# Bf16 parts of the normalised rows kept from the first expert block instead of made in the gather, with a new order of that block

## What was changed

In the first block each pair's normalised rows are now also cast to a bf16 high part (`high`, ScalarE), subtracted (`rest`, GpSimd), cast again (`middle`) and subtracted again (`low`), into a buffer `keep` that stays. The ring of normalised rows has 8 buffers instead of 4, and a buffer is free once `low` is done. The calls of the block on four engines are listed one by one in a new order, in place of loops. The gather reads the kept parts: it no longer normalises or splits, its loops are written out, and it has 4 result banks and 3 one-hot buffers instead of 2 and 2. Later, `first_out`, `put` and `gl` of the later blocks lie in the memory of `keep`.

```diff
+        keep = sb("keep", [P, 3, B * DM])
+        x_hi, x_mid, x_low = (keep[:, i].bitcast(BF16).rearrange("p (b c d) -> p b c d", b=B, c=2) for i in range(3))
...
-            XF = 4
+            XF = 8
...
@@ first block, GpSimd
+                def rest(n):
+                    pool.wait_ge(hi_ready, n + 1)
+                    pool.wait_ge(tp_ready, n + 1)
+                    nc.gpsimd.tensor_tensor(xf[:, n % XF], xf[:, n % XF], part_of(x_hi, n), ALU.subtract).then_inc(rest_ready, 1)
+
+                def low(n):
+                    pool.wait_ge(mid_ready, n + 1)
+                    nc.gpsimd.tensor_tensor(part_of(x_low, n), xf[:, n % XF], part_of(x_mid, n), ALU.subtract).then_inc(low_ready, 1)
...
-                for g in range(1, G4):
-                    residual(g)
...
+                residual(9)
+                rest(0)
+                rest(1)
+                residual(10)
+                rest(2)
...
@@ first block, ScalarE
+                def high(n):
+                    act.wait_ge(xf_ready, n + 1)
+                    nc.scalar.activation(part_of(x_hi, n), xf[:, n % XF], ACT.Copy).then_inc(hi_ready, 1)
+
+                def middle(n):
+                    act.wait_ge(rest_ready, n + 1)
+                    nc.scalar.activation(part_of(x_mid, n), xf[:, n % XF], ACT.Copy).then_inc(mid_ready, 1)
...
-                for n in range(PAIRS):
-                    g = group_of(n)
-                    turned(n)
...
-                    if n % 3 == 1 and n // 3 < EARLY:
-                        for h in range(FH):
-                            gelu(n // 3, h)
...
+                high(0)
+                scaled(6)
+                scaled(7)
+                turned(0)
+                inverse_x(1)
+                gelu(0, 0)
+                scaled(8)
+                turned(1)
...
@@ first block, VectorE
                     if n >= XF:
-                        dve.wait_ge(tp_ready, n - XF + 1)
+                        dve.wait_ge(low_ready, n - XF + 1)
...
+                norm(15)
+                products(5)
+                products(6)
+                counts()
+                shifted()
+                products(7)
+                scores_out()
...
@@ first block, TensorE
+                gate_up(0, 0)
+                gate_up(0, 1)
+                turn(1)
+                logits(0)
...
+                gate_up(5, 1)
+                logits(13)
+                logits(14)
+                logits(15)
+                gate_up(6, 0)
...
@@ gather
+    IP, XP, HOT = 2, 4, 3
+    AHEAD = 3
...
-                pe.wait_ge(low_ready, n + 1)
                 for h in range(2):
-                    parts = x_hi[:, bass.ds(n, 1), h, :], x_lo[:, par, 0, h, :], x_lo[:, par, 1, h, :]
-                    for i, part in enumerate(parts):
-                        mm = nc.tensor.matmul(xp[:, par], part, hot[:, par, h, :], start=(h + i == 0), stop=(h + i == 3))
+                    for i, part in enumerate(x_parts):
+                        mm = nc.tensor.matmul(xp[:, n % XP], part[:, n, h, :], hot[:, n % HOT, h, :],
+                                              start=(h + i == 0), stop=(h + i == 3))
...
+            for n in range(AHEAD):
+                index_copy(n)
+            for n in range(B):
+                if n + AHEAD < B:
+                    index_copy(n + AHEAD)
                 act.wait_ge(xp_ready, n + 1)
-                nc.scalar.activation(XG[:, :, bass.ds(n, 1), :], xp[:, par].rearrange("p (e c) -> p e c", e=E), ACT.Copy
+                nc.scalar.activation(XG[:, :, n, :], xp[:, n % XP].rearrange("p (e c) -> p e c", e=E), ACT.Copy
                                      ).then_inc(xp_free, 1)
```

More of the change, by code:

```diff
@@ L1013, in tiles_of, with part_of @@
                 return slice(CH * STARTS[g], CH * STARTS[g + 1])
+            def part_of(part, n):
+                return part[:, 2 * n:2 * n + 2].rearrange("p b c d -> p (b c) d")
             def hT(n):
@@ L1049, in _ @@
                                             base=-E * n, pattern=[[-1, E]], channel_multiplier=1).then_inc(masks_ready, 1)
-                for g in range(1, G4):
-                    residual(g)
[L1052 to L1056, removed]
+                residual(2)
+                residual(3)
+                residual(4)
+                residual(5)
+                residual(6)
+                residual(7)
+                residual(8)
+                residual(9)
[3 more added lines that the diff above has]
+                rest(2)
+                rest(3)
+                low(0)
+                low(1)
+                rest(4)
+                low(2)
+                residual(11)
+                residual(12)
+                rest(5)
+                residual(13)
+                low(3)
+                residual(14)
+                residual(15)
+                rest(6)
+                rest(7)
+                low(4)
+                low(5)
+                low(6)
+                rest(8)
+                rest(9)
+                low(7)
+                rest(10)
+                rest(11)
+                low(8)
+                rest(12)
+                rest(13)
+                rest(14)
+                low(9)
+                low(10)
+                low(11)
+                low(12)
+                low(13)
+                low(14)
+                rest(15)
+                expand_weights()
+                low(15)
+                pool.wait_ge(low_ready, PAIRS)
             @block.scalar
@@ L1104, in _ @@
                 inverse_o(1)
-                scaled(STARTS[1])
-                scaled(STARTS[1] + 1)
+                scaled(2)
+                scaled(3)
+                scaled(4)
+                scaled(5)
                 inverse_x(0)
-                for n in range(STARTS[1] + 2, STARTS[2]):
-                    scaled(n)
-                for n in range(PAIRS):
-                    g = group_of(n)
-                    turned(n)
[L1113 to L1129, removed]
-                    if n % 3 == 1 and n // 3 < EARLY:
-                        for h in range(FH):
-                            gelu(n // 3, h)
-                    if n and n % 3 == 0:
-                        evacuate(n // 3 - 1)
@@ L1135, in _ @@
-                take_logits(1)
[L1136 to L1144, removed]
+                inverse_o(2)
+                high(0)
+                scaled(6)
@@ new lines, in _ @@
+                scaled(7)
[4 more added lines that the diff above has]
+                turned(1)
+                scaled(9)
+                scaled(10)
+                turned(2)
+                gelu(0, 1)
+                high(1)
+                high(2)
+                middle(0)
+                turned(3)
+                high(3)
+                gelu(1, 0)
+                turned(4)
+                nc.scalar.preload_act_table_set(LOG_EXP)
@@ new lines, in _ @@
+                inverse_o(3)
+                evacuate(0)
+                scaled(11)
+                high(4)
+                inverse_x(2)
+                middle(1)
+                middle(2)
+                gelu(1, 1)
+                turned(5)
+                high(5)
+                scaled(12)
+                turned(6)
+                scaled(13)
+                middle(3)
+                scaled(14)
+                gelu(2, 0)
+                gelu(2, 1)
+                scaled(15)
+                turned(7)
@@ new lines, in _ @@
+                turned(8)
+                evacuate(1)
+                high(6)
+                take_logits(0)
+                middle(4)
+                high(7)
+                turned(9)
+                gelu(3, 0)
+                nc.scalar.preload_act_table_set(LOG_EXP)
+                inverse_x(3)
+                gelu(3, 1)
+                evacuate(2)
+                turned(10)
+                middle(5)
+                middle(6)
+                high(8)
+                gelu(4, 0)
@@ new lines, in _ @@
+                turned(11)
+                middle(7)
+                evacuate(3)
+                high(9)
+                turned(12)
+                middle(8)
+                high(10)
+                gelu(4, 1)
+                middle(9)
+                turned(13)
+                high(11)
+                turned(14)
+                evacuate(4)
+                gelu(5, 0)
+                middle(10)
+                turned(15)
+                middle(11)
+                gelu(5, 1)
+                high(12)
@@ new lines, in _ @@
+                high(13)
+                middle(12)
+                gelu(6, 0)
+                take_logits(1)
+                gelu(6, 1)
+                evacuate(5)
+                middle(13)
+                gelu(7, 0)
+                nc.scalar.preload_act_table_set(LOG_EXP)
+                exponents()
+                gelu(7, 1)
+                evacuate(6)
+                gelu(8, 0)
+                high(14)
+                gelu(8, 1)
+                high(15)
+                middle(14)
```

(215 more changed lines are left out.)

174 lines of the change are left out of this document (66 added, 108 removed).

## The computation

```python
x = x + layernorm(mamba(layernorm(x)))                 # x: (32, 256, 128)
h = layernorm(x)
# ffn(h), 16 experts, each takes cap = 32 tokens of each of the 32 sequences
scores = softmax(einsum('bsd,ed->bse', h, gate_w)).transpose(0, 2, 1)
topk_w, topk_idx = top_k(scores, 32)
x_tok = take_along_axis(h[:, None], topk_idx[..., None], axis=2)
g = einsum('becd,efd->becf', x_tok, Wg);  u = einsum('becd,efd->becf', x_tok, Wu)
eo = einsum('becf,edf->becd', gelu(g) * u, Wd) * topk_w[..., None]
out = scatter_add(eo, topk_idx)
shared = (gelu(h @ Ws_g.T) * (h @ Ws_u.T)) @ Ws_d.T
x = x + layernorm(out + shared)
```

## Where the time went without the edit

| | |
|---|---|
| median of 3 runs | 1336.34 us |
| the profiled execution's own time | 1338.06 us |
| its span | 1336.3 us |
| granted TensorE clock, mean | 0.957 |
| busy PE / DVE / ACT / POOL | 1118.7 / 1070.8 / 944.6 / 893.8 us |

### One profiled run, no edit

The page is one execution under the profiler, slowest core; times in us unless marked ns, Lnnn a source line. Parts: engine busy times, 40 slices in busy tenths (PEclk is TensorE's granted clock), DMA queues, the critical chain, the costliest instruction groups (busy, mean ns, idle before and its releaser), DMA issues. The chain is left out here.

```text
span 1336.3 us, 17096 instructions
## 1 busy us (share of the span) xinstructions
PE 1118.7 (84%) x4904; PEld 572.2 (43%) x4904; DVE 1070.8 (80%) x1399; ACT 944.6 (71%) x1699; POOL 893.8 (67%) x492
## 2 busy tenths in 40 slices
PE   3688988898898898898898886456998899999896
PEld 2333332342333333333333232144755346666696
DVE  7579999999999999999999999685483952222288
ACT  3678788788779779879878875255433966666786
POOL 0178999999999999999999999431011776000066
PEclk9989999999999999999999998667998999999998
DMA  5726545634725735644654563200000001111013
GB/s 167 153 66 132 120 105 127 137 86 126 165 63 123 173 74 117 158 96 113 140 117 107 126 143 95 76 0 0 1 0 25 0 0 36 38 44 36 12 33 95
DMA packets 48492, 114.51 MB, mean 86 GB/s; under 512 B 5824, under 2 KB 20928, under 8 KB 42304
## 3 DMA queue, kind: packets, MB, share of 16 engines
q1 hardware_dynamic: 46864, 112.62, 35.5%
q10 hardware_dynamic: 1584, 1.36, 0.3%
HBM read 75.16 MB, written 5.24 MB: 60 GB/s over the span
## 5 line engine op out<-in xcount | busy, mean ns | idle before, releaser
L680 POOL TENSOR_TENSOR states<-b_dup,dup 128x1024 f32<-128x1024 f32 x192 | 450.2, 2371 | 57.6 <-DMA dup<-dd 55.7
L689 POOL TENSOR_TENSOR states<-states,X 128x1024 f32<-128x1024 f32 x128 | 302.3, 2374 | 49.4 <-DVE states L741 49.4
L353 PE MATMUL yp<-states,fold 128*64 128x512 f32 x1024 | 254.1, 618 | 11.6 <-DVE states L750 7.8
L495 ACT ACTIVATE da<-dup,decay 128x512 f32<-128x512 f32 x384 | 245.8, 708 | 21.4 <-DVE states L750 11.4
L741 DVE TENSOR_TENSOR_SCAN states<-da,states 128x1024 f32<-128x1024 f32 x96 | 215.6, 2274 | 10.4 <-ACT da L495 10.3
L741 DVE TENSOR_TENSOR_SCAN da<-da,states 128x1024 f32<-128x1024 f32 x96 | 219.2, 2285 | 0.9
L750 DVE TENSOR_TENSOR states<-da,X 128x1024 f32<-128x1024 f32 x128 | 152.2, 1210 | 1.7
L1660 DVE TENSOR_TENSOR hx<-glx,upx 128x512 f32<-128x512 f32 x64 | 41.3, 684 | 126.6 <-ACT glx L1625 118.2
L353 PEld LDWEIGHTS yp<-states,fold 128*64 128x64 f32 x1024 | 63.7, 138 | 167.6 <-issue 151.4
L1849 POOL TENSOR_SCALAR put<-row_t,slot_i,slot_w 128x256 f32<-128x256 f32 x25 | 31.1, 1248 | 146.5 <-PE yss L1731 146.5
L299 PE MATMUL mp<-xhT,w_conv 128*128 (+1 forms) x192 | 91.2, 611 | 35.1 <-ACT prod L524 22.6
(11 more groups left out here) (199 smaller groups left out, 2087.7 us busy)
## 6 DMA issues: line engine op xcount, KB each, us to landing
dup<-dd SPq DMA_DIRECT2D x128, 256.0 KB, 8.1
X<-bc_rows SPq DMA_DIRECT2D x64, 512.0 KB, 8.5
b_dup<-bc_rows SPq DMA_DIRECT2D x32, 768.0 KB, 7.7
out<-X SPq DMA_DIRECT2D x3, 1024.0 KB, 5.1
wg<-in_wgT SPq DMA_DIRECT2D x16, 128.0 KB, 2.1
wu<-in_wuT SPq DMA_DIRECT2D x16, 128.0 KB, 2.1
wd<-in_wdT SPq DMA_DIRECT2D x16, 128.0 KB, 2.1
bc_rows<-bcf SPq DMA_DIRECT2D x16, 64.0 KB, 1.6
```

The costliest lines, as they stand in the source:

```text
L353: last = nc.tensor.matmul(yp[64 * i:64 * i + 64, :], fold[:], states[:, (2 * step + i) % RING, s, :], start=False, stop=(q == 3 and s == S ...
L495: ins = nc.scalar.activation(factors[:, s, :], dup[:, par, 0, h, g, :], ACT.Exp, scale=decay[:, col:col + 1])
L680: nc.gpsimd.tensor_tensor(states[:, i % RING], b_dup[:, par, s0:s0 + SPI, :], dup[:, par, 1, h, g, :].unsqueeze(1).broadcast_to([P, SPI, N ...
L689: nc.gpsimd.tensor_tensor(states[:, i % RING], states[:, i % RING], c_dup[:, par, s0:s0 + SPI, :], ALU.mult).then_inc(hc_pool, 1)
```

## On the chip

The kernel now needs 1.6% less time.

| | before | after |
|---|---|---|
| median, us | 1336.18 (4 runs, 1335.32 to 1336.62) | 1313.34 (4 runs, 1312.00 to 1318.05) |
| ratio after / before | | 0.9835, 95% interval 0.9814 to 0.9855 |
| span of the profiled execution, us | 1336.3 | 1316.3 |
| first block begins at, us | 861.05 | 864.41 |
| first block, us | 166.3 | 154.5 |

The kernel became 22.8 us faster by the medians. A block begins here with VectorE's first statistics, the gather with the first index matmul, and the rest with the first matmul of the experts. The profiled execution after is the slowest of its four, and its first block began 3.4 us later than before, although the Mamba half ahead of it is unchanged. Stage lengths are therefore compared, not clock times: -11.8 us in the first block, -11.4 us in the gather and -0.3 us behind it.

What follows compares the result with a forecast made beforehand. It took waits on other engines to bound the gather, TensorE-bound after the change, and saw TensorE idle in the first block before its shared network. 1336 - 12 (gather) - 7 (first block) = 1317 us, range 1304 to 1331.

Steps and rivals of the forecast that it cites:

- The gather: 12 us less, by TensorE becoming the bound.: Gather: waits on VectorE, ScalarE and GpSimd go, a batch falls from 1.87 to 1.52 us; counted 12 us.
- the forecast's 2 us: Gather's start: first product no longer stands behind eight normalisations, about 2 us less.
- The forecast's two parts, 11 and 2 us: Gather: 32 x 0.35 = 11 us from shorter batches, about 2 us from an earlier first product.
- The first block: 7 us less, net.: First block: new order fills TensorE idle time, added work takes part back; 7 us gained, the least certain term.
- TensorE's idle time of about 25 us: First block before its shared network: about 25 us of TensorE idle time lie in the gap the new order fills.
- the clock of 0.57: First block, ahead of the shared network: TensorE's clock while it was busy 5.77 of 10 us.
- the gap: First block, ahead of the shared network: stretch where TensorE was busy 5.77 of 10 us, about 25 us idle in it.
- The forecast's picture, shared-network matmuls of pairs 0 to 6 pulled into the gap: First block: the new order moves these matmuls into TensorE's idle time of about 25 us.
- The added work: 19 us on ScalarE, up to 45 us on GpSimd.: First block: 32 ScalarE casts of about 0.59 us, and 32 GpSimd subtractions of 512 elements by twice 0.71 us.
- slower normalisations beside a busy GpSimd: First block: slower VectorE normalisations and added ScalarE work take back part of about 25 us; no separate size.
- The strongest way to the other side, 1343 us,: First block: casts hold up ScalarE's in-order queue and wait for GpSimd, all 19 us land; slower had 0.06.
- The sum, 1317 us forecast: Whole kernel: 1336 - 12 - 7 = 1317 us, range 1304 to 1331.

## Review

### Why the prediction was right, and which of its sizes was not

**The main cause of the outcome is the new order of the first block, not the work taken out of the gather.** With the new order alone, and splitting and gather as before, the kernel took 1315.92 us (ratio 0.9835, the same as the full change); the full change, with only fewer gather buffers, took 1313.56 us beside it on the same chip. In the traces the order shortens the block by 20.2 us (166.3 to 146.1), the split put into it costs 8.4 us (to 154.5), and the gather without split and normalisation gives 11.4 us (63.6 to 52.2). The move of the work is worth about 3 us net by the traces, too little to show in the times; the order is worth 20. The order was tried together with the eight row buffers, but before VectorE never stood waiting for a free one. And the move needs a fitting order: with the split placed plainly into the old one the block took 193.1 us (in an execution 7 us above the median) and the kernel was 0.66% slower than before, with the whole gain of the gather in it.

**The gather: 12 us less, by TensorE becoming the bound.** Right, 11.4 us. A sequence takes 1.51 us, seven bf16 matmuls at 0.216 us, where 1.52 had been worked out from the dense stretches of before. The first product stands 1.8 us behind the first index matmul instead of 3.7, the forecast's 2 us. (The forecast's two parts, 11 and 2 us, make 13, and it counted 12. The measured gain is less, in part because the first six products came 0.43 us apart and not 0.22; the granted clock was 0.81 over the first 9 us.) That the waits came from the work, and not from too few buffers, is shown by the changed kernel with two result banks, two one-hot buffers and indices two ahead: 52.2 us again. Before, VectorE bounded this stage: it was busy 57.9 of 63.6 us, and 40 of 40 us in the middle. With GpSimd silent its marks fell from 753 to 348 ns as well.

**The first block: 7 us less, net.** The sign was right and the term was under-sized: 11.8 us. It was the step that counted TensorE's idle time of about 25 us and let the added work take part of it back, which leaves a price of 18 us for that work. The order gained 20.2 us and the added work cost 8.4. So both sizes were too large, and it is partly luck that their difference came as near as it did. Three things stand in place of the step.

- *The order's gross worth was 20.2 us, and only half of it is idle time.* Between before and the new order alone, TensorE's idle time in the block fell from 37.8 to 27.6 us. (The 25 us were read rightly: 24.7 us of it lay behind the first transposition. The new order cut these to 8.6 and let the first transposition come at 19.0 us instead of 13.1, behind more of VectorE's statistics.) The other 10.0 us are in the length of the same matmuls (128.5 to 118.5 us busy). The granted clock lies between its two levels (1.2 and 2.4 GHz) on average: 0.83 over the block before, 0.88 with the new order. Before, it came to stay at the full level only 80 us into the block (0.50 to 0.87 in each 10 us up to there), and until then TensorE had stood idle again and again; in the changed kernel it stayed there from 60 us on. (At the end of the block the mean was below 1 again in both: 0.94 over the last 26 us before, 0.88 over the last 15 us after.) The forecast quoted the clock of 0.57 and priced only the gap.
- *But the clock alone is worth only a part of that.* With matmuls that nothing reads put into TensorE's waits of the old order, the block's clock rose to 0.89, the real matmuls took 4.5 us less and the kernel became 0.43% faster (0.27 to 0.59), while the transposition of the seventh pair did not come earlier (51.9 against 51.8 us after the block's start). So the chain through the other engines bounds the first 50 us there. The order shortens the waits and the matmuls at once.
- *What the order takes away is waiting of one in-order queue behind another, in many places.* The largest single wait of VectorE in the old order came about so: ScalarE scales the last pairs late, so GpSimd's sums are late, so VectorE stands 9.10 us at the statistics with a ready product behind them, so TensorE waits 7.50 us. Moving just these calls removed both waits and gave 3.5 us of block, 0.35% of time; the rest went into the next waits and into slower matmuls behind them. The forecast's picture, shared-network matmuls of pairs 0 to 6 pulled into the gap, is only a part: six pairs' gate and up matmuls stand ahead of the last logits where five stood before, and those last logits came 88.6 us after the block's start instead of 96.6 (79.6 with the new order alone).

**The added work: 19 us on ScalarE, up to 45 us on GpSimd.** The lengths were near: 32 casts of 636 ns are 20.4 us, and 32 subtractions took 37.9 us. What each of them costs the block was not told apart in the forecast. In this order the casts cost nothing: with all of them kept and the subtractions cut to 8 elements, the block took 145.5 us, against 146.1 us with neither. All 8.4 us come from GpSimd. The forecast did name slower normalisations beside a busy GpSimd; their size was 581 ns against 393, 12 us of VectorE in a stretch where it was busy 9.7 to 9.9 of every 10 us up to 50 us into the block and 8.8 to 9.0 in the 30 us behind. That test shortens GpSimd's queue too, so the two are parted only by the waits for GpSimd's results in the changed kernel: VectorE's of 1.1 us and ScalarE's of 0.7 us.

**The strongest way to the other side, 1343 us,** in which the casts hold up ScalarE's queue and all their time lands on the chain, did not happen in this order. In the old order the split did lengthen the block, and the kernel took 1347 us, with VectorE waiting 20.89 us at the last statistics where it had waited 9.10; GpSimd stood idle for ScalarE's second casts twice in that time (7.60 and 5.16 us), with the residual sums queued behind. So it was again one in-order queue held up by another, here with GpSimd waiting for the casts; what the length of either kind of instruction added was not told apart. With the calls placed in the new order the same casts cost nothing.

The sum, 1317 us forecast and 1313.34 measured, is 4 us off, nearly all in the block's term.

### What to carry to other kernels

Before moving work into a block because an engine has idle time there, find out which engine bounds the block and what the moved instructions do to its instructions: here, in the new order, 20 us of casts on ScalarE were free and 38 us of GpSimd subtractions cost 8.4. When several in-order queues feed one another, try the new order by itself first, since it may carry most of the gain (20 of 23 us here) and the move little. And price a gap on TensorE twice, as idle time and as the slower clock that the matmuls around it get, but do not expect a removed wait to come back whole: here 9.1 us of it gave 3.5 us.

### What the runs showed of the hardware

In this kernel VectorE instructions are longer beside a busy GpSimd without any wait in the profile; it shows only in the instruction's length. The timeline of the changed kernel in the first block, VectorE and GpSimd:

```profile
913.15 2.57 POOL L1028 TENSOR_TENSOR X<-X,xhT 128x512 f32<-128x512 f32 x2
913.27 8.31 DVE L1337 TENSOR_SCALAR xf<-X,mvf,rstdf 128x128 f32<-128x128 f32 x12
915.68 1.15 POOL L1040 TENSOR_TENSOR xf<-xf,keep 128x512 f32<-128x512 f32 x1
916.79 1.17 POOL L1028 TENSOR_TENSOR X<-X,xhT 128x512 f32<-128x512 f32 x1
917.93 1.15 POOL L1044 TENSOR_TENSOR keep<-xf,keep 128x512 bf16<-128x512 f32 x1
919.04 1.17 POOL L1028 TENSOR_TENSOR X<-X,xhT 128x512 f32<-128x512 f32 x1
```

Twelve normalisations take 8.31 us here, and 3.16 us where GpSimd is quiet (at 888.19 us); the tile view gives them 331 / 341 / 1283 ns (least, median, most), so a few of them are longer by up to 0.94 us, near the length of one GpSimd instruction (1.15 to 1.23 us, subtractions and residual sums alike), and most keep their length. Which VectorE instructions suffer: the normalisations (393 to 581 ns in the mean), the bf16 marks of the gather (348 to 753 ns in the median), both with one SBUF input, and the softmax product with both inputs in SBUF (687 to 1185 ns, two instructions only); not the statistics (273 against 276 ns), nor the product that has one input in PSUM (683 against 682 ns). The Trainium skill, "SBUF — State Buffer", section "Who interferes with whom", describes this: a VectorE instruction in a two-port mode, or one with two SBUF inputs beside a GpSimd instruction that reads SBUF, needs ports that VectorE shares with GpSimd, and the one of the two that is issued second is blocked until the other is done. The traces agree with that rule in each of the kinds above, if the normalisations and the marks ran in a two-port mode and the statistics did not, which no run here shows.
